# A full-attention prologue in another order: first score units behind the key projections, queries in two parts, weight low halves in pieces

## What was changed

The order of PE's work in the prologue is changed: `queries(0)` alone stays ahead of the second turn; `scores(0)` comes behind the third key projection, `scores(1)` and `queries(1)` behind the fourth and the first values, and scores and values alternate from there. The eight `keep_clock` matmuls ahead of the first score unit go; after units 4 to 7 there are two each, nine at the end, and two new ones stand in stage B before the first exponential scores. DVE's and ScalarE's orders follow, and `split_first_x` moves behind the fifth unit. The DMAs that spread key group 1 are issued in stage A instead of stage B. GpSimd makes the low halves of the weights in pieces of 256 columns instead of 1024, and before the table `tab` instead of after it.

```diff
--- before.py
+++ after.py
@@ -52,7 +52,8 @@
 FINISHED = (slice(0, 4), slice(4, 6), slice(6, 8))
 FIRST_HEADS = {1: (0, 0), 2: (0, 1), 3: (1, 0), 4: (1, 1)}
 FIRST_SQUARES = {7: (0, 0), 9: (0, 1), 11: (1, 0), 13: (1, 1)}
-IDLE_START, IDLE_EACH, IDLE_LAST = 8, 2, 8
+IDLE_EACH, IDLE_LAST, IDLE_SEAM = 2, 9, 2
+LOW_PIECE = 256
 VCOL = GD + 1
 MLOW = HROWS // 2
 
@@ -233,7 +234,7 @@
         psq = ps[:, 1:3, :].rearrange("p b (g q) -> p (b g) q", q=OWN)
         ps_s = first["banks"]
         keybank = (ps_s[:, 0, 0, :], ps_s[:, 1, 0, :], ps[:, 0, :], ps[:, 3, :])
-        VBANK = (1, 2, 0, 3)
+        VBANK = (1, 0, 3, 2)
 
         x_in = [sem(f"x_in{j}") for j in range(CHUNKS)]
         w_in, eye_in, cst_in = (sem(n) for n in ("wA_in", "eye_in", "cst_in"))
@@ -264,6 +265,8 @@
                 for piece in KEY_PARTS:
                     sp.wait_ge(*((a_khi, c + 1) if piece[1] == 0 else (v_klo, c + 1)))
                     move_keys(sp, 0, piece, ks, ksplit, k_chunk[c], slice(c * BANK, (c + 1) * BANK))
+            for piece in KEY_PARTS:
+                move_keys(sp, 1, piece, ks, ksplit, k_in[1])
 
         @block.gpsimd
         def _(pool):
@@ -360,14 +363,16 @@
                 if i == 0:
                     from_identity()
             query_rows(0)
+            low_keys(1)
+            reduce(0)
+            low_keys(2)
+            low_keys(3)
+            reduce(1)
             query_rows(1)
-            low_keys(1)
-            split_first_x()
-            low_keys(2)
-            reduce(0)
-            low_keys(3)
-            for u in range(1, UNITS):
+            for u in range(2, UNITS):
                 reduce(u)
+                if u == UNITS // 2:
+                    split_first_x()
             dve.wait_ge(first["v_const"], 1)
             negated_maxima(dve, 0, part, nmax, mcols, maxima)
 
@@ -414,9 +419,8 @@
                                  (high_keys, i - 3)):
                     if 0 <= j < CHUNKS:
                         stage(j)
-                if i == CHUNKS - 1:
-                    high_queries(0)
-                    high_queries(1)
+                    if i == CHUNKS and stage is deviation:
+                        high_queries(0)
 
             def save_values(c):
                 act.wait_ge(p_v, c + 1)
@@ -430,6 +434,7 @@
                                ACT.Copy).then_inc(weights["w_split_hi"], 1)
 
             save_values(0)
+            high_queries(1)
             save_values(1)
             split_weights(0)
             save_values(2)
@@ -471,7 +476,7 @@
                 last.then_inc(p_max, 1)
 
             def values(c):
-                pe.wait_ge(*((v_qlo, c + 1) if c < 2 else (v_klo, c + 1)))
+                pe.wait_ge(*((v_qlo, 1), (v_klo, 3), (v_klo, 4), (v_qlo, 2))[c])
                 for t in range(4 * c, 4 * c + 4):
                     last = pe.matmul(ps[:, VBANK[c], t % 4 * P:(t % 4 + 1) * P], XT[:, t * P:(t + 1) * P], w[:, 1, :],
                                      start=True, stop=True)
@@ -488,25 +493,25 @@
             pe.wait_ge(w_in, 64)
             project(0)
             queries(0)
-            queries(1)
             turn(2)
             project(1)
             turn(3)
             project(2)
+            scores(0)
+            project(3)
             values(0)
-            project(3)
+            scores(1)
+            queries(1)
             values(1)
+            scores(2)
+            values(2)
+            scores(3)
+            values(3)
+            pe.wait_ge(a_v, 1)
             pe.wait_ge(a_khi, 1)
-            keep_clock(ps_s[:, 0, 1, :], IDLE_START)
-            for u in range(UNITS):
+            for u in range(4, UNITS):
                 scores(u)
-                if u == 1:
-                    values(2)
-                    pe.wait_ge(a_v, 1)
-                elif u == 2:
-                    values(3)
-                elif u > 2:
-                    keep_clock(ps[:, VBANK[0], :], IDLE_EACH)
+                keep_clock(ps[:, VBANK[0], :], IDLE_EACH)
             keep_clock(ps[:, VBANK[0], :], IDLE_LAST)
 
 
@@ -587,7 +592,7 @@
 
         @block.sync
         def _(sp):
-            for g in range(1, HGROUPS):
+            for g in range(2, HGROUPS):
                 for piece in KEY_PARTS:
                     move_keys(sp, g, piece, ks, ksplit, k_in[g])
 
@@ -604,14 +609,16 @@
         @block.gpsimd
         def _(pool):
             pool.dma_start(params["scales"][:].rearrange("p a l d -> p (a l d)"), lscales.broadcast_to([P, 4 * DEPTH * HD])).then_inc(par, 16)
+            for share in range(SHARES):
+                pool.wait_ge(weights["w_split_hi"], share + 1)
+                for at_col in range(share * INNER, (share + 1) * INNER, LOW_PIECE):
+                    cols = slice(at_col, at_col + LOW_PIECE)
+                    last = pool.tensor_tensor(weights["w_lo"][:, 0, cols], weights["w_raw"][:, cols],
+                                              weights["w_hi"][:, 0, cols].bitcast(F32), ALU.subtract)
+                last.then_inc(weights["w_split_lo"], 1)
             pool.wait_ge(par, 16 * PARAMS)
             pool.tensor_tensor(first["tab"][:], params["rope_sb"][:, WORK[0][1]], params["scales"][:, :, 0, :],
                                ALU.mult).then_inc(first["g_tab"], 1)
-            for share in range(SHARES):
-                cols = slice(share * INNER, (share + 1) * INNER)
-                pool.wait_ge(weights["w_split_hi"], share + 1)
-                pool.tensor_tensor(weights["w_lo"][:, 0, cols], weights["w_raw"][:, cols],
-                                   weights["w_hi"][:, 0, cols].bitcast(F32), ALU.subtract).then_inc(weights["w_split_lo"], 1)
 
             pool.wait_ge(v_mcols, DUOS)
             pool.wait_ge(p_pv, UNITS * (DUOS - 2))
@@ -728,6 +735,12 @@
 
         @block.tensor
         def _(pe):
+            def keep_clock(count):
+
+                for _ in range(count):
+                    pe.matmul(ps_e[:, ERING - 1, :], ident_r[:], qs[:, 2:4, :].rearrange("p g q -> p (g q)"), start=True,
+                              stop=True)
+
             def free_exp_slot(user):
                 n = ESLOT[user]
                 if n >= ERING:
@@ -780,6 +793,8 @@
 
                 i, k = k // 2, k % 2
                 w = UNITS * n + i
+                if (n, i, k) == (0, 0, 0):
+                    keep_clock(IDLE_SEAM)
                 if i == 0 and k == 0:
                     pe.wait_ge(a_max, n + 1)
                 for jj in range(2):
```

## The program it belongs to

```python
x  = L0_attn_x                                   # (1, 2048, 128)
xn = layernorm(x)                                # eps 1e-5
# A: full attention over all 2048 rows, 16 heads of 8
values, keys, queries = (xn @ Wv, xn @ Wk, xn @ Wq), each reshaped (n, s, 16, 8)
energy    = einsum('nqhd,nkhd->nqkh', queries, keys)
attention = softmax(energy / sqrt(8), axis=2)
s = einsum('nqkh,nkhd->nqhd', attention, values).reshape(n, s, 128) @ Wo + bo
# B: six layers on s2, which starts as xn: local attention (16 heads of 64, window 32) and a gated FFN
for i in range(6):
    s2 = attn_layer(shift_tokens(s2), Wqkv[i], q_scale[i], k_scale[i], Wo[i]) + s2
    s2 = ffn_layer(shift_tokens(s2), ln_g[i], ln_b[i], W1[i], b1[i], W2[i], b2[i]) + s2
out = x + s * silu(s2)
```

## Baseline

| what | value |
|---|---|
| time, median of 3 | 526.73 us (526.67 to 527.48) |
| the profiled execution's own time | 525.59 us |
| its span on the slowest core | 522.9 us (eight cores 519.6 to 522.9) |
| mean granted TensorE clock of the cores | 0.977 to 0.98 |
| PE busy | 476.7 us, 91% of the span |
| DVE busy | 433.8 us, 83% |
| ACT busy | 435.4 us, 83% |
| POOL busy | 261.3 us, 50% |
| stage A's last DVE work ends, stage B's first PE matmul | 40.3 us, 40.73 us |

### One profiled run, no edit

One profiled execution on the slowest core, in us unless ns is written; L12 is line 12 of the kernel. 1 busy time (PEld: TensorE's weight loads), 2 busy tenths in 40 slices (PEclk: granted clock), 3 DMA queues, 4 the chain that ended last, 5 costly groups with the idle time before them and its releaser, 6 DMA issues. The chain is left out here.

```text
span 522.9 us, 14150 instructions; the slowest of 8 cores (519.6 to 522.9 us)
## 1 busy us (share of the span) xinstructions
PE 476.7 (91%) x5054; PEld 353.5 (68%) x5054; DVE 433.8 (83%) x905; ACT 435.4 (83%) x891; POOL 261.3 (50%) x235
## 2 busy tenths in 40 slices
PE   0798799999889999999989789999999999999983
PEld 0564344445467878888868568788888888887763
DVE  6577899993788899999969798999999999999652
ACT  3755588897689998999979989899999999988754
POOL 9001400003578665766743787647756776656500
PEclk9997799999899999999999999999999999999997
DMA  7417920000044223323630144404424331433210
GB/s 199 141 40 202 244 89 1 2 3 1 1 123 115 63 70 81 88 66 93 188 101 2 42 122 126 155 14 119 107 67 158 82 81 43 129 82 78 57 31 10
DMA packets 24148, 44.65 MB, mean 85 GB/s; under 512 B 4944, under 2 KB 8800, under 8 KB 23792
## 3 DMA queue, kind: packets, MB, share of 16 engines
q1 hardware_dynamic: 22880, 41.90, 28.6%
q0 software_dynamic: 480, 1.40, 1.1%
q10 hardware_dynamic: 720, 0.46, 0.3%
HBM read 19.23 MB, written 0.13 MB: 37 GB/s over the span
## 5 line engine op out<-in xcount | busy, mean ns | idle before, releaser
L1019 POOL TENSOR_TENSOR rotn<-rot,rnorm 128x512 f32<-128x512 f32 x82 | 85.0, 1048 | 44.6 <-ACT rnorm L1251 41.1
L1015 POOL TENSOR_TENSOR rot<-rot 128x512 f32<-128x512 f32 x40 | 51.2, 1279 | 62.6 <-DVE rot L1069 62.4
L709 ACT ACTIVATE prob<-ps_e 128x512 f32<-128x512 f32 x128 | 69.3, 597 | 7.7 <-PE ps_e L789 6.1
L635 DVE TENSOR_REDUCE part<-banks 128x2 f32<-128x1024 f32 x56 | 66.0, 1220 | 6.3 <-PE banks L748 6.0
L1271 ACT ACTIVATE kT<-turns,halves 128x512 f32<-128x512 f32 x84 | 53.4, 694 | 9.7 <-PE turns L1330 8.6
L1341 PE MATMUL banks<-w_hi,x_hi 128*128 128x512 f32 x120 | 56.8, 473 | 4.5 <-issue 3.8
L1069 DVE TENSOR_TENSOR rot<-banks,tab 128x256 f32<-128x256 f32 x156 | 58.0, 412 | 0.0
L1066 DVE TENSOR_TENSOR rot<-banks,tab 128x512 f32<-128x512 f32 x78 | 53.2, 683 | 4.2 <-POOL tab L1002 2.2
L1330 PE MATMUL turns<-ident,rotn 128*128 128x128 f32 x328 | 47.2, 276 | 6.2 <-POOL rotn L1019 3.8
L1008 POOL TENSOR_TENSOR rot<-rot 128x512 f32<-128x512 f32 x38 | 48.1, 1283 | 4.4 <-DVE rot L1069 4.4
L1341 PE MATMUL banks<-w_hi,x_lo 128*128 128x512 f32 x120 | 47.9, 399 | 0.0
(11 more groups left out here) (180 smaller groups left out, 1136.5 us busy)
## 6 DMA issues: line engine op xcount, KB each, us to landing
big<-big SPq DMA_DIRECT2D x120, 128.0 KB, 2.3
w_raw<-in_lqkv SPq DMA_DIRECT2D x18, 512.0 KB, 4.4
big<-big SPq DMA_DIRECT2D x80, 64.0 KB, 2.0
wo_sb<-in_lwo SPq DMA_DIRECT2D x6, 512.0 KB, 5.7
w_sb<-in_lw SPq DMA_DIRECT2D x6, 384.0 KB, 6.2
ks<-w_hi SPq DMA_DIRECT2D x6, 256.0 KB, 7.2
w_sb<-in_lw SPq DMA_DIRECT2D x6, 192.0 KB, 5.9
xin<-in_x_all SPq DMA_DIRECT2D x4, 256.0 KB, 7.1
```

What stands on the lines that cost most here:

```text
L635: dve.tensor_reduce(part[:, n % 2, i // CHUNK, :, i % CHUNK:i % CHUNK + 1], ps_s[:, u % SRING], AX.X, ALU.max).then_inc(v_max, 1)
L709: act.activation(prob[:, u % PSLOTS], ps_e[:, ESLOT["exp", u] % ERING], ACT.Exp, scale=GD ** -0.5).then_inc(a_exp, 1)
L1015: pool.tensor_tensor(rot[:, 1, HEADS[h]], rot[:, 1, HEADS[h]], rot2[:, 1, HEADS[h]], ALU.add).then_inc(g_addk[h], 1)
L1019: pool.tensor_tensor(rotn[:, part, HEADS[h]], rot[:, part, HEADS[h]], rnorm[:, part, HEADS[h]].unsqueeze(2).broadcast_to([P, PAIRS, HD]), ...
```

## On the chip

New time over old: 0.9893, so faster.

The changed kernel took 520.70 us (median of 4 runs, 520.16 to 523.86), the kernel before 526.95 us (median of 4, 526.67 to 527.48). The medians differ by 6.25 us. The ratio, which is taken of the means, is 0.9893, 95% interval 0.9868 to 0.9918: faster by about 5.7 us. The profiled execution took 520.19 us.

What follows compares the result with a forecast made beforehand. The prediction took DVE's eight reductions to set the prologue's end and lost DVE time to slow stage B's start: 526.7 - 1.3 - 5.1 = 520.3 us, range 517.5 to 524.3.

Steps and rivals of the forecast that it cites:

- The chain of eight reductions: End of the prologue: DVE's reductions, ending at 39.59 us before, were to end near 38.3 us, 1.3 us earlier.
- the sum: The forecast total: 526.7 us less 1.3 us in the prologue and 5.1 us at stage B's start, 520.3 us.
- The seam gives 5.1 of the 6.6 us: Start of stage B, 44 to 62 us: of 6.6 us of time lost there, 5.1 us were to be regained.
- The wait on PE (2.9 us): Start of stage B: a 2.9 us wait on PE was to go once GpSimd's low halves were done earlier.
- the second fall of the clock: Start of stage B: the clock's fall behind the 2.9 us wait on PE was to go with that wait.
- the first fall: Clock fall at 45 us after PE's gaps, making 1.7 us per unit of 1.22; its going was less sure.
- GpSimd starts about ten microseconds earlier: GpSimd's low halves were to be done before the second maxima are due; one piece could hold DVE 0.6 us only.
- Nothing later depends on this stretch: After the prologue and the start of stage B: the gain was to pass through whole to the end.
- The way to a slower kernel: Prologue without eight filling matmuls: clock at half, six units 0.5 us slower each, about 529 us; slower given 0.05.
- prologue term: The prologue's share of the forecast gain: DVE's eight reductions ending 1.3 us earlier.
- seam term: The share of the forecast gain at the start of stage B: 5.1 us of 6.6 us lost.

## Looking back

### Why the prediction was right in its total, and which terms were mis-sized

The kernel went from 526.95 to 520.70 us; 520.3 us was predicted, in a range of 517.5 to 524.3. Three stages are spoken of: the prologue, from the first key projection to the end of the first negated maxima, and duo 1 and duo 2, from there to the end of the second and of the third; the last two are the seam. The main cause is what the prediction named. GpSimd's subtractions for the weights' low halves lay over the second negated maxima, and two DVE operations on four columns took 3.4 us beside them in place of 0.34 us; PE waited 2.6 us for them, and its granted clock was 0.66 from 52 to 62 us, where it is 1.00 in the changed kernel. Given GpSimd's part alone (pieces, ahead of the table), the kernel before took 521.68 us, 0.9929 of its 525.32 us; with that part alone undone, the changed kernel took 524.12 us, 0.998 of it. The rest is the prologue, 2.65 us shorter on the average of the cores.

Point by point:

- **"The chain of eight reductions in the prologue ends 1.3 us earlier."** Direction right, size half. The first maxima came 2.65 us earlier, counted from the first key projection. The prediction let PE feed the third reduction from about 30 us; it started at 27.78 us on a core whose projections began at the same time as on the core read before. Most of it is the eight filling matmuls ahead of the first score unit, 2.1 us of PE's program, whose removal the sum gave no price of its own: with them alone removed from the kernel before, the prologue fell by 1.58 us.
- **"The seam gives 5.1 of the 6.6 us lost there."** Mechanism right, size too large: duo 1 and 2 together took 24.19 instead of 28.25 us, 4.1 us less. On core 0 DVE was busy 14.58 us from 44 to 62 us, where 10.7 us were useful before and 17.0 us would fit: 2.4 us of DVE's work, 2.6 us of time, are still lost, and the sum left 1.5 us for that.
- **"The wait on PE (2.9 us) and the second fall of the clock go."** Right, though the wait was 2.63 us on the core read and 2.66 us on average: from 52 to 62 us the granted clock is 1.00 instead of 0.66, with PE busy 10.00 of 10 us instead of 7.37.
- **"Whether the first fall goes too is less sure."** It stayed: the granted clock is 0.57 from 44 to 52 us on core 0 before and after. The two new fillers did not hold it, and the 5.1 us held no cost for them. Up to the second maxima the changed kernel took 0.9 us longer than the kernel before, and without the two fillers just that went: duo 1 was 0.9 us shorter. But in the same profile duo 2 was 0.9 us longer, through two cores with a longer stretch of low clock, and duo 1 and 2 together were 24.15 us against 24.19. So the fillers may be the larger part of the excess of 1.0 us; it is not shown.
- **"GpSimd starts about ten microseconds earlier, and a piece could hold DVE for 0.6 us only."** It started at 41.14 instead of 51.45 us, and with the pieces alone in the kernel before, still over the maxima, the second of the two operations took 0.61 to 0.66 us on all cores. But the pieces were not needed: in the changed kernel, whole subtractions at the early place gave 520.01 us, 0.9891 of the kernel before.
- **"Nothing later depends on this stretch."** Right within 0.34 us: from the third maxima to the end 453.51 us before and 453.85 us after.
- **The way to a slower kernel, half clock in the prologue.** It did not come: the granted clock is 1.00 from 20 to 40 us on all eight cores. Its "about 529 us" is 529.7 us if six times 0.5 us are added to 526.7 us.
- **What the sum left out.** An operation on four columns in the first microseconds took 3.05 and 3.95 us beside GpSimd's memsets on two of eight cores (0.17 to 1.03 us on the others), which began their projections at 18.51 instead of 15.6 to 16.1 us and became the slowest of the profiled execution. By stages the cores gained 6.7 us (2.65 + 4.06), by their mean span 5.7 us, and the slowest core's span 4.6 us.

The DMAs of the second key group, moved out of the seam, were not tried alone. The GpSimd part alone, with these DMAs still in the seam, gave 4.4 us over duo 1 and 2, so nothing of the seam's gain is left for them to explain.

So the total was met partly by luck: a prologue term 1.35 us too small stood against a seam term 1.0 us too large, and the 6.25 us between the medians came from runs of the changed kernel that spread over 3.7 us; by the ratio of the means the gain is 5.7 us, against 6.4 predicted.

Without GpSimd's part the rest of the change was worth only 0.2% of the time: its prologue was 2.6 us shorter, but duo 1 and 2 took 30.25 us against 28.25 before. A prologue that ends earlier on the subtractions does not explain these 2.0 us. With the eight filling matmuls alone removed from the kernel before, the two held operations took 4.01 us, as long as here (3.54 us before), and duo 1 and 2 were only 0.24 us longer. Of the 2.0 us, 0.5 are the longer holds and 0.9 lie ahead of them, where the two new filling matmuls stand (the changed kernel took 0.9 us less there without them); 0.6 us of duo 2 stay unexplained.

The Trainium skill, page "SBUF — State Buffer", section "Who interferes with whom", says that casts in DVE's two-port modes, and DVE operations with two SBUF inputs beside a GpSimd instruction that reads SBUF, are blocked for the whole of GpSimd's instruction when that one was first, and that reductions are not. This case's trace agrees: beside 2.3 us subtractions the cast took 1.18 us and the subtraction with two inputs 2.26 us instead of 0.17 us, while reductions of 1,024 columns beside them kept their 1.23 us.

### What to carry to other kernels

Look for tiny VectorE operations that last much longer than their twins elsewhere in the trace, and see whether they end with a GpSimd instruction: moving that work by a few microseconds, or cutting it so that one instruction is short, gave more here (3.6 us) than all the rest of the change without it (1.2 us). Price such a hold with what follows it, since PE, idle for 2.6 us, ran the next microseconds at half clock. Try filling matmuls one place at a time: the eight that were dropped had cost 1.58 us of the prologue, and the two that were added went with 0.9 us more of duo 1, while neither changed whether the clock fell in the traces here.

### What the runs showed of the hardware

- Filling matmuls in a gap are not sure to keep the clock: two of them (0.74 us) ahead of the first exponential scores left the fall in place (granted clock from 44 to 52 us 0.57 on core 0, 0.57 to 0.83 on the eight cores), while eight in the prologue could be removed with the granted clock still at 1.00 from 20 to 40 us.
- How long the low clock lasts differs from core to core in one run of one program: duo 2 took 10.6 to 11.2 us on most cores and 14.5 us on one or two of eight in three of the six variants, with no PE wait for the maxima in any of them.
- A DVE operation can last through more than one GpSimd instruction. Beside subtractions it went on at the end of the current one (0.66 us beside pieces of 0.69 us), but beside a row of 16 memsets of 0.47 us each a TENSOR_SCALAR on four columns took 3.95 us on one core, over several of them to the end of the last, and 0.17 us on another.
